# Softmax probabilities of an attention layer transposed by VectorE and DMA instead of TensorE

### Which function is being tuned?

```python
q = jnp.einsum('bsh,he->bse', x, w_q).reshape(b, sq, GROUPS, HPG, KVC)
kv = jnp.einsum('bsh,he->bse', x, w_kv)
scores = jnp.einsum('bqgpd,bkgd->bgqpk', q, k) * (SCALE / LAYER_INDEX)
scores = jnp.where(causal[None, None, :, None, :], scores, -jnp.inf)
probs = jax.nn.softmax(scores, axis=-1).astype(x.dtype)
ctx = jnp.einsum('bgqpk,bkgd->bqgpd', probs, v).reshape(b, sq, HEADS * KVC)
return jnp.einsum('bse,eh->bsh', ctx, w_dense)
...
x = _layernorm(x + _L0_attn_ref(x, w_q, w_kv, w_dense), axis=-1)
x = _layernorm(x + _L0_ffn_ref(x, W_up, W_gate, W_down), axis=-1)
```

### What does the change do?

VectorE transposes each 32x32 block of the divided probabilities in place of TensorE's 128x128 transposes, writing to a buffer `turned`. Sixteen transfers inside SBUF per head then bring the blocks to their partitions, into `pt_lo`. ScalarE rounds them from there to `pt_hi`, and GpSimd subtracts in place to leave the low half in `pt_lo`. The values product of a head moves from the next pass to the one after that, and takes its columns in four quarters. Divisions, reciprocals and block transposes are interleaved by tile; the split of the next query stands behind them on VectorE, where it stood ahead of the division. The banks that held transposed probabilities now hold the key and value projections; the loads of the first pieces, of the residual and of the weights are issued at other places; the feed-forward ring has 3 buffers instead of 4.

```diff
-PT_CHUNKS = (((0,), 0, 512), ((1, 3), 512, 512), ((2,), 1024, 256))
+PAIRS = (0, 4, 7, 9)
+PER_A = PW // 4
+RUNS = {0: ((0,),), 1: ((0, 1),), 2: ((0, 1), (2,)), 3: ((0, 1), (2, 3))}
+HALVES = ((0, 128), (128, PER_A))
+TURNS = 16
-FRAW = 4
+FRAW = 3
...
+            def turn(head, par):
+                sp.wait_ge(turn_done, head + 1)
+                sp.sem_inc(sp_passed, 1)
+                sp.wait_ge(ctx_ready, START + head - 1)
+                for a in range(4):
+                    for kb in range(4):
+                        sp.dma_start(
+                            pt_lo[32 * kb:32 * kb + 32, par, a * PER_A:(a + 1) * PER_A].bitcast(F32),
+                            turned[32 * a:32 * a + 32, par, kb * PER_A:(kb + 1) * PER_A]).then_inc(turn_landed[par], 16)
...
+            def pt_low(head, par):
+                for half, (lo, hi) in enumerate(HALVES):
+                    pool.wait_ge(pt_hi_done, START + head * 2 + half + 1)
+                    to = in_quarters(pt_lo[:, par, :], lo, hi)
+                    nc.gpsimd.tensor_tensor(to, to.bitcast(F32), in_quarters(pt_hi[:, :], lo, hi).bitcast(F32),
+                                            ALU.subtract).then_inc(pt_split, 1)
...
+            def pt_high(pairs, par):
+                act.wait_ge(turn_landed[par], 16 * TURNS * (pairs + 2))
+                for lo, hi in HALVES:
+                    copy(in_quarters(pt_hi[:, :], lo, hi),
+                         in_quarters(pt_lo[:, par, :], lo, hi).bitcast(F32)).then_inc(pt_hi_done, 1)
...
+            def divide(head, par, i):
+                dve.wait_ge(rinv_done, head * 4 + i + 1)
+                t = probs[:, S_SBUF[i]:S_SBUF[i] + P * (i + 1)]
+                nc.vector.tensor_scalar(t, t, rinv[:, par, i:i + 1], None, ALU.mult).then_inc(normed, 1)
+            def turn(head, par, i):
+                dve.wait_ge(normed, START + head * 4 + i + 1)
+                for js in RUNS[i]:
...
+                    to = turned[:, par, :].rearrange("p (kb c r) -> p c kb r", kb=4, r=32)
+                    to = to[:, place:place + step + 1:step, :, :] if step else to[:, place:place + 1, :, :]
+                    last = nc.vector.transpose(to, probs[:, at:at + P * len(js)].rearrange(
+                        "p (j kb k) -> p j kb k", kb=4, k=32))
...
-                        pt_low(g * N + n, 2)
+                    dve.wait_ge(turn_landed[par], 16 * TURNS * (g * (N // 2) + n // 2 + 1))
+                    reciprocal(head, par, 0)
+                    reciprocal(head, par, 1)
+                    divide(head, par, 0)
+                    divide(head, par, 1)
+                    reciprocal(head, par, 2)
+                    turn(head, par, 0)
+                    divide(head, par, 2)
+                    turn(head, par, 1)
+                    reciprocal(head, par, 3)
+                    turn(head, par, 2)
+                    divide(head, par, 3)
+                    turn(head, par, 3).then_inc(turn_done, 1)
...
-                    if n:
-                        transposes_ab(g * N + n - 1, (n - 1) % 2)
...
-                    def pv_before():
-                        pv(g * N + n - 1, g * B + (b if h else b - 1) + 1)
+                    if n >= 2:
+                        pv(g * N + n - 2, n % 2, g * B + (n - 2) // HPG + 1)
...
+                for j in range(QT):
+                    if j < 2:
+                        pe.wait_ge(pt_split, START + head * 2 + j + 1)
+                    of = slice(32 * PAIRS[j], 32 * (PAIRS[j] + QT - j))
+                    to = in_quarters(ps[:, CTX_BANK, :], 32 * j, P)
+                    p_hi = in_quarters(pt_hi[:, :], of.start, of.stop)
+                    p_lo = in_quarters(pt_lo[:, par, :], of.start, of.stop)
+                    for v, p in ((v_hi, p_hi), (v_hi, p_lo), (v_lo, p_hi)):
+                        last = mm(to, v[:, j * P:(j + 1) * P], p, start=n == 0, stop=n == 3 * QT - 1)
```

More of the change, by code:

```diff
@@ L93, in layer @@
         v_lo = sb("v_lo", [P, S], F32R)
-        probs = sb("probs", [P, 2, PW])
+        probs = sb("probs", [P, PW])
+        turned = sb("turned", [P, 2, PW])
         pt_hi = sb("pt_hi", [P, PW], F32R)
-        pt_lo = sb("pt_lo", [P, PW], F32R)
-        mid_hi = sb("mid_hi", [P, 2, HPG, S], F32R)
-        mid_lo = sb("mid_lo", [P, 2, HPG, S], F32R)
+        pt_lo = sb("pt_lo", [P, 2, PW], F32R)
+        mid_hi = sb("mid_hi", [P, 6, S], F32R)
+        mid_lo = sb("mid_lo", [P, 6, S], F32R)
         mask = sb("mask", [P, S], mybir.dt.bfloat16)
@@ L135, in x1_at, with mid_place, mid_of, hidden_of @@
             return k, slice(b * S, (b + 1) * S), CTX_BANK if m < N_EARLY else X1_BANKS[m % 2]
-        sil = probs[:, 0, 0:1024].rearrange("p (a s) -> p a s", a=2)
+        sil = probs[:, 0:1024].rearrange("p (a s) -> p a s", a=2)
         hid = [raw[:, n, :] for n in (0, 1)]
         below = [raw[:, n, :] for n in (2, 3, 4)]
+        def mid_place(b, h):
+            return (b % 2) * 2 + h if h < 2 else 2 + h
+        def mid_of(b, h):
+            return mid_hi[:, mid_place(b, h), :], mid_lo[:, mid_place(b, h), :]
+        def hidden_of(b, et):
+            if et >= 2 and b % 2 == 0:
+                at = slice((et - 2) * S, (et - 1) * S)
+                return pt_hi[:, at], pt_lo[:, 0, at]
+            return mid_of(b, et)
+        def in_quarters(ap, lo, hi):
+            return ap.rearrange("p (a c) -> p a c", a=4)[:, :, lo:hi]
+        def by_query(ap):
+            return ap.rearrange("p (a i r) -> p i a r", a=4, i=QT)
+        def in_fours(ap):
+            return ap.rearrange("p (i a r) -> p i a r", a=4, i=QT)
         x_nat = x.rearrange("b (t p) d -> b p t d", p=P)
@@ L147, in layer @@
         fraw_landed = [sem(f"fraw_landed{i}") for i in range(FRAW)]
-        resid_loaded = sem("resid_loaded")
+        x_landed = [[sem(f"x_landed{b}{k}") for k in range(KT)] for b in range(B)]
+        resid_loaded = [sem(f"resid_loaded{b}") for b in range(B)]
+        turn_landed = [sem(f"turn_landed{p}") for p in range(2)]
         zeroed = sem("zeroed")
@@ L221, in layer @@
         stored = sem("stored")
-        first = ([("k", 0, 0)] + [("x", 0, k) for k in range(KT)] + [("q", 0, 0), ("v", 0, 0)]
-                 + [("q", 0, h) for h in (1, 2, 3)] + [("x", b, k) for b in (1, 2, 3) for k in range(KT)])
+        first = [("k", 0, 0), ("q", 0, 0), ("v", 0, 0), ("q", 0, 1), ("q", 0, 2), ("q", 0, 3)]
+        x_pieces = [("x", b, k) for b in range(B) for k in range(KT)]
         current = [("d", 0, h) for h in range(HPG)]
@@ L241, in layer, with staged, first_landed @@
         PER_SLOT = 16 * (PER_G // RAW)
[L244 to L247, removed]
+        on_vector = [("k", 0, 0)] + x_pieces[:KT] + [("q", 0, 0), ("v", 0, 0), ("q", 0, 1)]
+        on_pool_x = x_pieces[KT:]
+        on_pool_w = first[4:]
         NW_FIRST = len(on_pool_w)
+        def staged(piece):
+            kind, b, k = piece
+            return resid[:, b * QT + k, :] if kind == "x" else raw[:, slot_of["first", piece], :]
+        def first_landed(engine, piece):
+            kind, b, k = piece
+            if kind == "x":
+                engine.wait_ge(x_landed[b][k], 16)
+            else:
+                engine.wait_ge(raw_landed[slot_of["first", piece]], landed_at["first", piece])
         def parts(piece):
@@ L295, in _, with load_first @@
[L295 to L299, removed]
+            def load_first(piece):
+                kind, b, k = piece
+                if kind == "x":
+                    sp.dma_start(staged(piece), x_t[b, k]).then_inc(x_landed[b][k], 16)
+                else:
+                    sp.dma_start(staged(piece), source(piece, 0)).then_inc(raw_landed[slot_of["first", piece]], 16)
@@ new lines, in _ @@
+            for par in range(2):
+                sp.sem_inc(turn_landed[par], 16 * TURNS)
+            load_first(first[0])
+            for piece in x_pieces[:KT] + first[1:5] + x_pieces[KT:2 * KT]:
+                load_first(piece)
+            sp.wait_ge(first_split, 1)
+            load_first(first[5])
+            for piece in x_pieces[2 * KT:]:
+                load_first(piece)
+            sp.wait_ge(first_split, len(on_vector))
+            def turn(head, par):
[7 more added lines that the diff above has]
+                            turned[32 * a:32 * a + 32, par, kb * PER_A:(kb + 1) * PER_A]).then_inc(turn_landed[par], 16)
@@ L300, in _, with load_ffn @@
+            def load_ffn(m, at):
+                w, et = order0[m]
+                sp.dma_start(fraw[:, at % FRAW, :], (w_up, w_gate)[w][0, et]).then_inc(fraw_landed[at % FRAW], 16)
+            order0 = [(w, et) for et in range(ET) for w in (0, 1)]
+            loads = {1: (0, 1), 2: (2, 3), 3: (4,), 6: (5,), 7: (6,), 8: (7,), 9: (8,), 11: (9,)}
+            resid_loads = {1: 0, 2: 1, 5: 2, 9: 3}
             with sp.Fori(0, G) as g:
@@ L303, in load @@
                     s = slot_of["loop", piece]
-                    if m >= RAW:
```

(192 more changed lines are left out.)

319 lines of the change are left out of this document (117 added, 202 removed).

### What did one profiled run look like?

How to read it: one execution, slowest core, us unless ns; L and a number is a source line. 1 busy time by engine, 2 the same in 40 slices (tenths; PEclk the granted TensorE clock), 3 DMA queues, 4 the chain that set the end, 5 groups by cost and what they waited for, 6 DMA issues and landing times.

```text
span 1156.7 us, 18049 instructions
## 1 busy us (share of the span) xinstructions
PE 1120.1 (97%) x5718; PEld 957.3 (83%) x5718; DVE 727.6 (63%) x1745; ACT 461.7 (40%) x1130; POOL 228.9 (20%) x177
## 2 busy tenths in 40 slices
PE   7799999999999999999999999999999999999997
PEld 6688878888887888888888888888888888888886
DVE  5666676675657666657666677777655545445566
ACT  4454444445444445454444545534232222222221
POOL 6820031030004003001201100033124204204001
PEclk9999999999999999999999999999999999999999
DMA  6720001020010102001010000111101102102011
GB/s 201 245 65 20 27 20 46 22 56 22 25 28 10 48 20 64 19 29 28 1 49 19 27 20 10 37 38 37 37 13 61 36 9 63 36 9 63 0 73 73
DMA packets 26257, 49.42 MB, mean 43 GB/s; under 512 B 2608, under 2 KB 2608, under 8 KB 26160
## 3 DMA queue, kind: packets, MB, share of 16 engines
q1 hardware_dynamic: 19248, 35.66, 9.8%
q10 hardware_dynamic: 6912, 12.59, 3.7%
HBM read 44.04 MB, written 4.19 MB: 42 GB/s over the span
## 4 chain that ended last, share of the span: by engine, by line
PE 85%; DVE 6%; issue 4%; ACT 3%; DMA 1%; ACTq 0%; DVEq 0%; POOL 0%; SPq 0%; POOLq 0%
PE ps L982 59%; PE ps L1249 9%; PE ps L1034 9%; PE ps L1008 5%; DVE probs L819 2%; ACT probs L542 2%; DVE pt_lo L627 1%; DVE negmax L785 1%; PE ps L1078 1%; PE ps L1114 1%; DVE probs L780 1%; ACT qt_hi L488 0%; ACT mid_hi L484 0%; PE ps L1215 0%; DMA raw<-in_w_q 0%
## 5 line engine op out<-in xcount | busy, mean ns | idle before, releaser
L982 PE MATMUL ps<-xt_hi,wa_hi 128*128 128x512 f32 x512 | 202.9, 396 | 0.5 <-DVE wa_lo L627 0.5
L982 PE MATMUL ps<-xt_hi,wa_lo 128*128 128x512 f32 x512 | 199.4, 390 | 0.0
L982 PE MATMUL ps<-xt_lo,wa_hi 128*128 128x512 f32 x512 | 199.4, 389 | 0.0
L542 ACT ACTIVATE probs<-probs,negmax 128x128 f32<-128x128 f32 (+3 forms) x256 | 140.9, 552 | 93.2 <-DVE negmax L785 93.2
L480 ACT CAST pt_hi<-ps 128x512 fp32r<-128x512 f32 (+1 forms) x192 | 93.4, 524 | 115.3 <-PE ps L1008 110.5
L627 DVE TENSOR_TENSOR qt_lo<-ps,qt_hi 128x512 fp32r<-128x512 f32 x64 | 44.2, 691 | 148.4 <-ACT qt_hi L488 148.3
L436 POOL TENSOR_SCALAR raw<-fraw,nthr 128x512 f32<-128x512 f32 x48 | 89.6, 1873 | 215.1 <-DVE wa_hi L702 118.5
L627 DVE TENSOR_TENSOR pt_lo<-ps,pt_hi 128x512 fp32r<-128x512 f32 (+1 forms) x192 | 109.3, 596 | 13.0 <-ACT pt_hi L480 12.9
L1008 PE MATMUL ps<-ident,probs 128*128 128x128 f32 x640 | 92.8, 276 | 25.3 <-DVE probs L819 20.0
L982 PEld LDWEIGHTS ps<-xt_hi,wa_lo 128*128 128x128 f32 x512 | 96.1, 188 | 20.3
L982 PEld LDWEIGHTS ps<-xt_hi,wa_hi 128*128 128x128 f32 x512 | 96.1, 188 | 19.6 <-DVE wa_lo L627 0.9
(11 more groups left out here) (116 smaller groups left out, 2034.3 us busy)
## 6 DMA issues: line engine op xcount, KB each, us to landing
raw<-in_x_t SPq DMA_DIRECT2D x16, 256.0 KB, 2.9
raw<-in_w_q SPq DMA_DIRECT2D x16, 256.0 KB, 2.6
fraw<-in_w_up ACTq DMA_DIRECT2D x16, 256.0 KB, 2.7
fraw<-in_w_gate ACTq DMA_DIRECT2D x16, 256.0 KB, 2.6
resid<-in_x SPq DMA_DIRECT2D x4, 1024.0 KB, 10.9
raw<-in_w_dense SPq DMA_DIRECT2D x16, 256.0 KB, 3.7
fraw<-in_w_down ACTq DMA_DIRECT2D x16, 256.0 KB, 2.6
fraw<-in_w_up SPq DMA_DIRECT2D x16, 256.0 KB, 2.6
```

The lines of the kernel that those rows point to most:

```text
L542: nc.scalar.activation(t, t, ACT.Exp, bias=negmax[:, n % 2, i:i + 1], scale=SCALE, accum_out=rowsum[:, n % 2, i:i + 1]).then_inc(exp_done, 1)
L982: last = mm(bank_ap, w, v, start=n == 0, stop=n == len(terms) - 1)
```

### How long did it take before?

| | before |
|---|---|
| median of 3 runs | 1160.9 us (1160.15 to 1163.15) |
| span of the profiled execution | 1156.7 us |
| TensorE busy | 1120.1 us, 97% |
| VectorE busy | 727.6 us, 63% |
| ScalarE busy | 461.7 us, 40% |
| GpSimd busy | 228.9 us, 20% |
| moved by DMA | 49.42 MB |

### What did the forecast say?

TensorE was taken to bound attention: 1160.9 less 92.8 of transposes and some 18 of waits gives 1050 us, with 10 to 15 us given back. Likeliest 1063 us, range 1042 to 1112.

### Did it help?

The edit cost 1.7% of the run time.

The changed kernel takes 1181.1 us (1180.3 to 1184.1, 4 runs) against 1161.1 us before (four runs), a ratio of 1.017 with a 95% interval of 1.015 to 1.019. It is slower, where 1063 us had been forecast. The profiled execution has a span of 1178.7 us.

The account below looks back on a forecast made before the run.

Parts of the forecast that it names:

- the step of the prediction that failed: Transfer queue: sixteen transfers at 0.34 us an issue make 5.4 us, covered by one more head of delay.
- the extra head of delay: Values product one head later: claimed to cover the sixteen transfers' 5.4 us of issuing and their landing.
- the 10.5 us that a head was to take: Attention heads: TensorE's time a head after the change, against VectorE's 8.5 us; before it 12.3 us a head.
- The mechanism of the gain: Attention on TensorE: 640 transposes, 92.8 us, and 25.3 us of waiting ahead of them go, all on the path.
- VectorE was forecast at 8.5 us a head: VectorE in attention: loses low halves, 1.7 us a head, gains block transposes and some 0.5 us of reciprocals.
- The block transposes, forecast as five: VectorE, each head: five block transposes of 1,280 columns at the division's pace, some 1.4 to 1.8 us.
- forecast 3.3: GpSimd, each head: low halves at 1,323 ns for 512 columns take 3.3 us, which fits.
- The strongest way to a slower kernel: VectorE's chain: block transposes at half pace, slowed beside GpSimd, make 13 us a head, about 1205 us; slower given 0.13.
- The seam: Hand-over to the second layer: with heads without output tiles, 10 to 15 us of the gain given back.
- the heads without output tiles: Attention: VectorE's chain of about 9.5 us against TensorE's about 9.1 us of matmuls; shares the 10 to 15 us given back.

### Why was the prediction wrong?

**The main cause: the sixteen issues a head fill the sync queue.** This is the step of the prediction that failed. The forecast priced an issue at 0.34 us, from a 256 KB load out of HBM on another queue, got 5.4 us a head, and said that the extra head of delay covers them. Each transfer from 32 partitions to 32 keeps the queue 0.59 us (median), and sixteen take 10.0 us, nearly the whole of the 10.5 us that a head was to take, before any other load or wait on that queue. A delay covers a transfer's landing, not a queue that needs as much time for each head as the head has. In the changed kernel the queue waited for VectorE's blocks only 25.5 us in 64 heads. With four transfers of the same bytes in place of sixteen it waited 459.1 us, a steady head (heads 8 to 52) came down from 11.72 to 10.81 us, and the kernel took 1120.8 us in place of 1181.1. These 60 us are more than the whole loss against the kernel before. The four transfers leave each block in its group of 32 partitions, so that kernel doesn't compute the layer: it shows the cause, and is no remedy.

**The mechanism of the gain was right.** TensorE's transposes were on the path. With four transfers in place of sixteen, steady heads take 10.81 us against 12.17 before, a gain of 1.36 us a head where the forecast had put 1.7 (10.5 us a head). The values product in quarters seems to cost little, though no run took it alone: its 512-column matmuls take 416, 402 and 402 ns in the stretch 100 to 800 us of the changed kernel against 389 before, under a granted clock of 0.96 against 1.00.

**VectorE and GpSimd were sized about right.** VectorE was forecast at 8.5 us a head and takes 491.41/57 = 8.6. The block transposes, forecast as five in 1.4 to 1.8 us, are six in 134.1/64 = 2.1 us. GpSimd takes 3.1 us a head, forecast 3.3. The strongest way to a slower kernel had been named as VectorE's chain, stretched by slow block transposes; leaving out five of its six block transposes left a steady head at 11.72 us, so that chain was not what paced the steady part; the 13 us that this gained (1167.9 us) came in the last heads and behind them.

**The seam was far undersized.** At the hand-over from the last heads to the feed-forward block and in the heads without output tiles the forecast gave back 10 to 15 us together. The stretch from the last head's row maxima to the sixth hidden unit of the feed-forward block grew from 38.7 to 67.8 us, by 29. Two orders in it are shown to cost. In the last group's heads the low half of the second layer's input had been put behind division and block transposes on VectorE: with four transfers a head, taking it ahead of them brought the time from 1120.8 to 1113.4 us. The loads of the first feed-forward pieces wait in the sync queue behind the last heads' transfers: with three of them issued from ScalarE's queue the time fell further, from 1113.4 to 1104.2 us, and the seam from 60.7 to 53.7 us.

**What stays open.** Of the 118 us between forecast and result, runs account for 60 + 7 + 9 = 77 (rounded). The other 41 no run explains. With all three edits the trace shows where they lie: in the seam, which is still 53.7 us against 38.7, in the last eleven heads at 11.9 us each against the 10.5 forecast, in the steady part at 10.8 against 10.5, and in the first heads. Neither did a run relieve the queue in a kernel that makes the whole exchange, by issuing part of the transfers from another queue, say; how much of the 60 us such a kernel would gain is open. The traces show TensorE still waiting 10.9 us in the last heads for the next query's low half, which stands behind the same VectorE chain and the second layer's early work; no run moved that one.

### What carries over to other kernels?

Work moved from an engine to transfers was paid twice here: in landing, which a delay by one more stage can hide (with four transfers ScalarE's wait for them, 92.8 us of the stretch 100 to 800 us, was gone), and in issuing, which it didn't hide. Count the issues in one period (here a head), take the issue time from a transfer of the same kind, and compare the sum, with everything else on that queue, with the period; where the two come close, the queue is the new bound. Then look at what stands behind those issues on the same queue, and behind the longer chains on the in-order engines, at the places where one stage hands over to the next.

### What did the runs show of the hardware?

- A transfer inside SBUF from 32 partitions to 32 (40 KB in rows of 1,280 bytes) keeps the sync queue for 591 ns, one of 128 partitions (160 KB) for 596, and a load of 256 KB from HBM on the same queue for 342; the first two land in 1.9 and 2.2 us. The Trainium skill, "DMA: Bandwidth & Descriptors", section "Anatomy of one DMA" (for transfers issued by GpSimd), puts about 50 ns on the sequencer's dispatch, says that many descriptors can be emitted before their cost shows, and that completion rather than setup dominates the fixed cost. These traces, of another queue, agree on the descriptors (four times the rows, 5 ns more). The setup is larger here: 591 ns is some twelve times that dispatch, and with sixteen transfers in a row, each landing 1.9 us after its issue, the 10.0 us of issuing are the larger part.
- TensorE's granted clock fell in a long idle gap. In the changed kernel TensorE was idle for 14.5 us ahead of 798.38 us, and from 790 to 810 us the granted clock was 0.65 in the mean, part of it at 1.2 GHz and part at 2.4. Matmuls of 512 columns started 0.43 us apart after the gap and 0.23 us apart again from 804 us on, so this gap cost more than its length. The stretch with the columns of busy times, then TensorE's timeline:

```profile
790.00:810.00 20.00, 11.62 (x48) 9.95 (x49) 12.32 (x20) 5.16 (x9) 14.39 (x9) 0.65 0.30 86
```
```profile
798.38 0.77 PE L1131 MATMUL ps<-pt_hi,v_hi 128*128 128x512 f32 x1 [14.53 <-DVE mid_lo L725]
798.94 0.63 PE L1131 MATMUL ps<-pt_lo,v_hi 128*128 128x512 f32 x1
799.37 0.63 PE L1131 MATMUL ps<-pt_hi,v_lo 128*128 128x512 f32 x1
...
804.53 0.40 PE L1096 MATMUL ps<-xt_lo,wa_hi 128*128 128x512 f32 x1
804.76 0.39 PE L1096 MATMUL ps<-xt_hi,wa_lo 128*128 128x512 f32 x1
```
